# A four-layer graph network: one pair of edge groups in ten of passes 3 and 4 summed through a weighted matrix on TensorE

### What does this kernel compute?

```python
def _rgcn_conv(x, src, dst, edge_type, edge_weight, W, root, bias):
    xj = x[src]
    m = jnp.zeros((xj.shape[0], W.shape[2]), dtype=x.dtype)
    for r in range(W.shape[0]):                     # 4 relations
        mask = (edge_type == r).astype(x.dtype)[:, None]
        m = m + mask * (xj @ W[r])
    m = m * edge_weight[:, None]
    out = jax.ops.segment_sum(m, dst, num_segments=x.shape[0])
    return out + x @ root + bias
...
h = jax.nn.relu(_rgcn_conv(x, src, dst, edge_type, ew, W1, root1, b1))
h = _rgcn_conv(h, src, dst, edge_type, ew, W2, root2, b2)
return h
```

### What does the change do?

Of the 104 pairs of a pass, the pairs 10, 20, ..., 100 (ten) are no longer gathered. For each tile of such a pair a matrix A is built that has a row for each node and, for each of 4 relations and 12 places of destination, a column; an entry is the summed weight of the edges from that node. VectorE writes two kinds of one-hot (`late_lo`, by the source's low bits and weighted, and `late_code`), TensorE multiplies them into A (`unit_fill`), ScalarE empties the banks into `late_a`, and TensorE multiplies A by the node rows (`unit_use`) and the sums by the relations' weights. The weight is cut into three bf16 pieces. The work of a pair is cut into ten units, one ahead of and behind each pair h below 100: a unit is four tiles by ten of the 50 blocks of nodes. The gather buffers go from six to four, the result banks from three to two. Pass 3 also keeps its results as rows (`h1`), with two more transposes for each block, and spreads a block's steps over more pairs.

```diff
-LATE, LATE_HOTS, LATE_BANKS, LATE_LAG, NODE_LAG = 6, 4, 3, 2, 3
+LATE, LATE_HOTS, LATE_BANKS, LATE_LAG, NODE_LAG = 4, 4, 2, 2, 5
+PERIOD = 10
+D_PAIRS = range(PERIOD, PAIRS, PERIOD)
+G_PAIRS = [h for h in range(PAIRS) if h not in D_PAIRS]
+TW = 12
+D_COLS = len(D_PAIRS) * PU
+RANGES = 5
+RHI = NT // RANGES
+CW = RELS * TW
+PIECES = 3
+D_UNITS = len(D_PAIRS) * 2 * RANGES
+TAKES = D_UNITS * U + D_UNITS // RANGES
...
+        late_a = [x.rearrange("p (u t c) -> p u t c", u=U, t=RHI)
+                  for x in (work[:, 7680:7680 + U * RHI * CW], w_both[:, 0:U * RHI * CW])]
+        CODE = RHI * CW // 2
+        late_code = [x[:, at:at + CODE].bitcast(BF16)
+                     for x, at, n in ((work, 3072, 3), (work, 9600, 2), (work, 4864, 2), (src_hi, 0, 1))
+                     for at in range(at, at + n * CODE, CODE)]
+        late_lo = sb("late_lo", [P, 2, U * PIECES, P], BF16)
...
-                n = (p - 3) * PAIRS + h
+            for i, h in enumerate(G_PAIRS):
+                n = (p - 3) * len(G_PAIRS) + i
                 if n >= LATE:
-                    pool.wait_ge(late_seg, n - LATE + 1)
+                    pool.wait_ge(late_seg, seg_of(n - LATE))
                     pool.sem_inc(gate, 1)
                 for o in range(2):
                     fetch(pool, p, 2 * h + o, late_gat[n % LATE][:, o * U:(o + 1) * U, :], late_gathered[n % LATE])
...
+            if p == 3:
+                dense_setup(dve)
...
+                if h in D_PAIRS:
+                    places[h] = load_bases(dve, PAIRS + D_PAIRS.index(h) * PU)
...
+                    if h - LATE_LAG in D_PAIRS:
+                        for c in range(PU):
+                            there = acc[:, 0, bass.ds(places[h - LATE_LAG][c], TW)]
+                            ins = dve.tensor_tensor(there, there, into[:, c * TW:(c + 1) * TW], ALU.add)
+                            if c + 1 < PU:
+                                done(dve, ins)
+                        ins.then_inc(late_added, 1)
+                    else:
+                        there = acc[:, 0, bass.ds(at[h - LATE_LAG], PAIR_WIN)]
+                        dve.tensor_tensor(there, there, into[:, 0:PAIR_WIN], ALU.add).then_inc(late_added, 1)
                     node(dve, h - LATE_LAG)
+                if h < D_UNITS:
+                    unit_codes(dve, p, h)
...
+        def unit_codes(dve, p, k):
+            n = (p - 3) * D_UNITS + k
+            pair, part = divmod(k, 2 * RANGES)
+            o, hr = divmod(part, RANGES)
+            if n >= 2:
+                dve.wait_ge(a_filled, FILLS_BEFORE + (n - 1) * U)
+            first = pair * PU + o * U
+            if hr == 0:
+                for u in range(U):
+                    for i in range(PIECES):
+                        dve.tensor_scalar(late_lo[:, n // RANGES % 2, u * PIECES + i, :], iota_b[:, :],
+                                          d_lo[:, first + u:first + u + 1], d_w[i][:, first + u:first + u + 1],
+                                          ALU.is_equal, ALU.mult)
+            for u in range(U):
+                ins = dve.tensor_scalar(late_code[n % 2 * U + u], late_iota, float(hr * RHI * CW), d_code[:, first + u:first + u + 1],
+                                        ALU.add, ALU.is_equal)
+            ins.then_inc(code_ready, 1)
+
+        def takes_before(p, k):
+            return TAKES_BEFORE + (p - 3) * TAKES + k * U + k // RANGES
+
+        def unit_take(p, k, copy, eng):
+            n = (p - 3) * D_UNITS + k
+            if k and k % RANGES == 0:
+                eng.wait_ge(a_used, USES_BEFORE + n)
+                copy(d_sum[:, (k // RANGES - 1) % 2, :], bank[D_BANK][:, 0:U * CW]).then_inc(a_taken, 1)
+            if k == D_UNITS:
+                return
+            if n >= 2:
+                eng.wait_ge(a_used, USES_BEFORE + n - 1)
+            for u in range(U):
+                eng.wait_ge(a_filled, FILLS_BEFORE + n * U + u + 1)
+                copy(late_a[n % 2][:, u, :, :].rearrange("p t c -> p (t c)"), bank[A_BANKS_AT[u % 2]][:, 0:RHI * CW]
+                     ).then_inc(a_taken, 1)
+
         def late_pe(pe, p, before, node):
             slow_pe(pe, p, before)
+            if p == 3:
+                pe.wait_ge(n2_step, len(UNITS) * 4)
+                pe.wait_ge(rel_emptied, emptied(0, BLKS))
+            else:
+                pe.wait_ge(rel_emptied, emptied(1, BLKS))
             for h in range(PAIRS):
-                n = (p - 3) * PAIRS + h
-                pe.wait_ge(late_gathered[n % LATE], (n // LATE + 1) * 16 * PU)
-                pe.wait_ge(late_ready, n + 1)
-                if n >= LATE_BANKS:
-                    pe.wait_ge(late_added, n - LATE_BANKS + 1)
-                for u in range(PU):
-                    mm = pe.matmul(bank[4 + n % LATE_BANKS][:, 0:PAIR_WIN], late_gat[n % LATE][:, u, :],
-                                   late_hot[:, n % LATE_HOTS, u * PAIR_WIN:(u + 1) * PAIR_WIN], start=(u == 0), stop=(u == PU - 1))
+                m = (p - 3) * PAIRS + h
+                if h < D_UNITS:
+                    unit_fill(pe, p, h)
+                if h in D_PAIRS:
+                    pe.wait_ge(a_taken, takes_before(p, h))
+                    pe.wait_ge(late_added, m - LATE_BANKS + 1)
+                    for o in range(2):
+                        sums = d_sum[:, o, :].rearrange("p (u r w) -> p u r w", u=U, r=RELS)
+                        for r in range(RELS):
+                            mm = pe.matmul(bank[4 + m % LATE_BANKS][:, o * U * TW:(o + 1) * U * TW].rearrange("p (u w) -> p u w", u=U),
+                                           w_rel[p - 3][:, r, :], sums[:, :, r, :], start=(r == 0), stop=(r == RELS - 1))
+                else:
+                    n = (p - 3) * len(G_PAIRS) + G_PAIRS.index(h)
+                    pe.wait_ge(late_gathered[n % LATE], (n // LATE + 1) * 16 * PU)
+                    pe.wait_ge(late_ready, n + 1)
+                    if m >= LATE_BANKS:
+                        pe.wait_ge(late_added, m - LATE_BANKS + 1)
+                    for u in range(PU):
+                        mm = pe.matmul(bank[4 + m % LATE_BANKS][:, 0:PAIR_WIN], late_gat[n % LATE][:, u, :],
+                                       late_hot[:, n % LATE_HOTS, u * PAIR_WIN:(u + 1) * PAIR_WIN], start=(u == 0), stop=(u == PU - 1))
                 mm.then_inc(late_seg, 1)
                 node(pe, h)
+                if h < D_UNITS:
+                    unit_use(pe, p, h)
             for h in range(PAIRS, PAIRS + NODE_LAG):
                 node(pe, h)
+
+
+        def unit_fill(pe, p, k):
+            n = (p - 3) * D_UNITS + k
+            pe.wait_ge(code_ready, CODES_BEFORE + n + 1)
+            for u in range(U):
+                if u >= 2:
+                    pe.wait_ge(a_taken, takes_before(p, k) + u - 1)
+                elif k:
+                    pe.wait_ge(a_taken, takes_before(p, k - 1) + u + 3)
+                for i in range(PIECES):
+                    mm = pe.matmul(bank[A_BANKS_AT[u % 2]][:, 0:RHI * CW], late_lo[:, n // RANGES % 2, u * PIECES + i, :],
+                                   late_code[n % 2 * U + u], start=(i == 0), stop=(i == PIECES - 1))
+                mm.then_inc(a_filled, 1)
+
+        def unit_use(pe, p, k):
+            n = (p - 3) * D_UNITS + k
+            pe.wait_ge(a_taken, takes_before(p, k) + U)
+            rows = X if p == 3 else h1
+            for t in range(RHI):
+                at = k % RANGES * RHI + t
+                mm = pe.matmul(bank[D_BANK][:, 0:U * CW].rearrange("p (u c) -> p u c", u=U), rows[:, at, :],
+                               late_a[n % 2][:, :, t, :], start=(at == 0), stop=(at == NT - 1))
+            mm.then_inc(a_used, 1)
...
+        def rel2_rest(pe, k):
+            pe.wait_ge(rel_emptied, emptied(1, k) + 2)
+            pe.matmul(bank[2][:, :], b_xT[:, P:2 * P], w_rel[1].rearrange("p r f -> p (r f)"),
+                      start=True, stop=True).then_inc(rel_mm, 1)
+            for j in range(BT):
+                mm = pe.transpose(bank[0][:, j * P:(j + 1) * P], b_xT[:, j * P:(j + 1) * P], ident[:, :])
+            mm.then_inc(rel_mm, 1)
...
-            for h in range(PAIRS + LATE_HOTS):
-                if h < PAIRS:
-                    n = (p - 3) * PAIRS + h
+            for h in range(PAIRS + LATE_HOTS + 2):
+                if h in G_PAIRS:
+                    n = (p - 3) * len(G_PAIRS) + G_PAIRS.index(h)
                     if n >= LATE_HOTS:
-                        act.wait_ge(late_seg, n - LATE_HOTS + 1)
+                        act.wait_ge(late_seg, seg_of(n - LATE_HOTS))
...
+                if 0 <= h - LATE_HOTS + 1 <= D_UNITS:
+                    unit_take(p, h - LATE_HOTS + 1, lambda to, x: act.activation(to, x, ACT.Copy), act)
                 if h == LATE_HOTS - 1:
                     first()
-                for k in due(h - LATE_HOTS, 0):
-                    node(k)
+                node(h - LATE_HOTS)
```

(121 more changed lines are left out.)

5 lines of the change are left out of this document (1 added, 4 removed).

### What does the profiler show before the change?

One profiled execution on the slowest core, in us unless ns is written; L12 is line 12 of the kernel. 1 busy time (PEld: TensorE's weight loads), 2 busy tenths in 40 slices (PEclk: granted clock), 3 DMA queues, 4 the chain that ended last, 5 costly groups with the idle time before them and its releaser, 6 DMA issues. The chain is left out here.

```text
span 5064.5 us, 57007 instructions
## 1 busy us (share of the span) xinstructions
PE 3000.2 (59%) x18556; PEld 2425.6 (48%) x18556; DVE 1500.4 (30%) x5844; ACT 1800.9 (36%) x4884; POOL 3002.3 (59%) x3155
## 2 busy tenths in 40 slices
PE   4888888888887889699962334333332333323333
PEld 3777777777774666466642233222232232323233
DVE  4676667667673222533320000000000000000000
ACT  0333333333341001311133545444453343534434
POOL 4565555556504665366646666666665666666665
PEclk7888898998898999799975555555555555555555
DMA  5555555555545655466631222221221111111111
GB/s 170 163 168 171 167 166 172 167 172 166 170 127 145 168 166 164 116 186 196 198 91 50 60 58 59 54 58 53 59 60 47 46 50 47 50 48 49 50 46 42
DMA packets 413114, 556.61 MB, mean 110 GB/s; under 512 B 67041, under 2 KB 287969, under 8 KB 412545
## 3 DMA queue, kind: packets, MB, share of 16 engines
q0 software_dynamic: 114112, 262.48, 19.1%
q1 hardware_dynamic: 277184, 264.23, 17.3%
q10 hardware_dynamic: 21506, 26.10, 1.5%
HBM read 450.01 MB, written 102.55 MB: 109 GB/s over the span
## 5 line engine op out<-in xcount | busy, mean ns | idle before, releaser
L528 POOL DMA_INDIRECT work<-table_rel,reli x1664 | 1571.9, 945 | 875.5 <-issue 501.5
L1123 PE MATMUL bank<-work 128*128 128x72 f32 x3328 | 688.9, 374 | 1071.7 <-issue 1006.5
L1123 PEld LDWEIGHTS bank<-work 128*128 128x128 f32 x3328 | 665.4, 292 | 1097.5 <-issue 1035.4
L528 POOL DMA_INDIRECT work<-table_pre,srci x832 | 796.9, 958 | 555.2 <-issue 232.4
L1108 DVE TENSOR_TENSOR acc<-acc,bank 128x72 f32 x208 | 47.8, 230 | 2305.7 <-remote 1920.0
L1915 ACT ACTIVATE work<-work,ew,src_lo 128x72 f32<-128x72 f32 x1664 | 584.9, 433 | 308.7 <-remote 216.8
L1910 ACT ACTIVATE work<-iota,local 128x72 f32<-128x72 f32 x1664 | 445.9, 342 | 619.4 <-remote 474.7
L856 ACT ACTIVATE X<-bank 128x468 f16<-128x468 f32 (+1 forms) x520 | 276.2, 545 | 722.9 <-PE bank L801 395.0
L764 PE MATMUL bank<-w1a,work 128*128 128x256 f32 x1664 | 497.2, 426 | 39.9 <-issue 22.4
L1062 PE MATMUL bank<-work,acc 128*128 128x360 f16 x2574 | 473.8, 330 | 58.0 <-issue 25.9
L528 POOL DMA_INDIRECT work<-table_mean,srci x312 | 303.5, 973 | 237.2 <-issue 85.0
(11 more groups left out here) (264 smaller groups left out, 3075.7 us busy)
## 6 DMA issues: line engine op xcount, KB each, us to landing
work<-adj SPq DMA_DIRECT2D x104, 720.0 KB
adj<-X SPq DMA_DIRECT2D x130, 450.0 KB
work<-ea_cols SPq DMA_DIRECT2D x208, 256.0 KB
work<-adj SPq DMA_DIRECT2D x52, 810.0 KB
work<-table_rel,reli POOLq DMA_INDIRECT x1664
work<-table_pre,srci POOLq DMA_INDIRECT x832
table_rel<-work ACTq DMA_DIRECT2D x25, 512.0 KB
table_rel<-work SPq DMA_DIRECT2D x25, 512.0 KB
```

The source lines that it names most:

```text
L528: pool.indirect_dma_start(into[:, u, :], None, tables[p], bass.IndirectOffsetOnAxis(ap=idx_of(p)[:, t:t + 1].bitcast(U32), axis=0)).then_i ...
L1123: mm = pe.matmul(bank[4 + n % LATE_BANKS][:, 0:PAIR_WIN], late_gat[n % LATE][:, u, :], late_hot[:, n % LATE_HOTS, u * PAIR_WIN:(u + 1) * P ...
```

### How fast was the old version?

| | us |
|---|---|
| median of 3 runs | 5058.91 (5056.05 to 5066.01) |
| the profiled execution, its time | 5066.48 |
| the profiled execution, its span | 5064.5 |
| TensorE matmuls busy in the span | 3000.2 (59%) |
| GpSimd busy in the span | 3002.3 (59%) |
| ScalarE busy in the span | 1800.9 (36%) |
| VectorE busy in the span | 1500.4 (30%) |

### What was predicted before the run?

TensorE was to bound passes 3 and 4 in place of GpSimd: about 2130 us of work, busy 84%, makes about 2535 us, 90 more than now. Predicted 5150 us, range 4900 to 5450.

### What happened to the run time?

Slower: a run takes 6.0% more time than it did.

| | before | after |
|---|---|---|
| median, us | 5059.77 (5047.75 to 5067.13, 10 runs) | 5373.35 (5331.17 to 5420.40, 9 runs) |
| the profiled execution: time, span | 5066.48, 5064.5 | 5327.28, 5325.2 |
| TensorE busy in the span | 3000.2 (59%) | 4086.5 (77%) |
| GpSimd busy in the span | 3002.3 (59%) | 2875.0 (54%) |

The ratio is 1.0604, 95% interval 1.0577 to 1.0631; it is of the fast runs alone and leaves out the slowest one after the change, while the medians above, of all, lie 314 us apart. The profiled execution was the fastest after the change and is 261 us longer than the one before.

The account below looks back on a forecast made before the run.

Parts of the forecast that it names:

- its side: Whole kernel, faster or slower: slower 0.59, faster 0.36, the same 0.05.
- dropping 160 gives back about 235 us: Passes 3 and 4: 160 gathers fewer at 1.47 us each give back about 235 us if the pace holds.
- TensorE's work about trebles and the bound moves to it: Passes 3 and 4: TensorE's work trebles to about 2130 us, and the bound moves from GpSimd to TensorE.
- The price: TensorE's work in passes 3 and 4, priced from the busier passes at clock 0.89: about 2130 us.
- The fills: TensorE in the units: 12 fills of 480 columns, 2.9 us a unit; two hundred units, put at 580 us.
- the uses: TensorE in the units: 10 fp32 uses of 192 columns, two records each, 4.8 us a unit; put at 960 us.
- the 72-column matmuls: TensorE's matmuls for the 188 gathered pairs that stay: 188 x 16 x 0.135, about 410 us.
- the node work: TensorE's node work in passes 3 and 4: about 100 us.
- at 84% the two passes last about 2535 us: Passes 3 and 4: TensorE's 2130 us of work, at 84% busy, takes about 2535 us, 90 more than now.
- the hand-over of the matrix banks between TensorE and ScalarE: Waits the units bring: the third fill waits until ScalarE has emptied the first bank, 0.56 us.
- the clock would be near that of the busy passes (0.89): TensorE's prices in passes 3 and 4 are taken from the busier passes, where the clock was 0.89.
- ScalarE and VectorE have room: Passes 3 and 4: neither bounds; ScalarE is busy 237 of 500 us and gets 2.3 us more a pair.

### Why the size of the forecast was wrong, and its side right by luck

The main cause: in passes 3 and 4 TensorE is held up while GpSimd issues gathers, and the change put TensorE on the path. TensorE and ScalarE with the new units, but with one gather a pair, need 1848 us for passes 3 and 4 (1856 with plain loads issued by SyncE). The gathers without the units need 2219. Together they need 2700 us, 481 more than the longer of the two. Against the 2435 of the kernel before, fewer gathers gave back 216 and their joint running took 481: 265 us more, against 261 over the whole span of the profiled executions.

- That the kernel before goes at 1.47 us a gather, and that dropping 160 gives back about 235 us: right. With the units left out the kernel measured 0.956 of before, 216 us less in these passes.
- That TensorE's work about trebles and the bound moves to it: it grew 2.3 times, from 823 to 1904 us, and the bound did move, as GpSimd waits 640 us for TensorE where it waited 59. The price was too high, 2130 us forecast against 1904. The fills were put at 580 us and came to 667, the uses at 960 and came to 750, the 72-column matmuls at 410 and came to 445, the relation products at 80 and came to 55, and the node work at 100 and came to about 140. These overlap, so that they add up to more than the 1904.
- **The step that failed** is "at 84% the two passes last about 2535 us". TensorE was busy 71% of the time, and 2700 us passed. The 84% was taken from the passes 0 to 2 and the waits were laid on the hand-over of the matrix banks between TensorE and ScalarE. The hand-over is small: with one gather a pair the idle time before the fills was 198 us (0.99 a unit), with all gathers 775. The 577 us between them came with the gathers, beside which TensorE's signals come late: in one wait followed in the trace, 10.6 us after the recorded end of the matmul, and for 48 of 164 recorded signals of finished units 4 us or more, against 1 of 201 with one gather a pair. With the 263 us by which the same matmuls took longer (below), the 577 make 840 of the 852 us that the gathers cost. With one gather a pair TensorE was busy 89% (1641 of 1848).
- The side was right by luck. The price of the work was 226 us too high, and that hid part of the missing waits: with the measured 1904 us the forecast's 84% gives 2267 us, 168 less than the kernel before, and so a faster kernel.
- What could have warned: in the kernel before, TensorE already sat 1006 us idle by "issue" before its 72-column matmuls, waiting for nothing that the profile shows, 459 us of it in single steps of 1.5 to 3 us. The forecast counted that as spare time. The passes that gave the 84% could not warn: gathers ran there at the same rate (one per 1.79 us, against 1.80), and TensorE had 95 us of waits of 4 us or more in 2400, against 589 in 2700.
- That the clock would be near that of the busy passes (0.89): only partly. It was 0.82 with the gathers and 0.98 with one gather a pair, where the same instructions took 263 us less. Behind a wait of 10.3 us the granted clock was 0.50 in place of 1.00, and three fill records took 1.38 us, as long as six had taken before it.
- That ScalarE and VectorE have room: not contradicted. Giving the copies to VectorE made the kernel slower (ratio 1.070). Two gather buffers for four (1.049) and gathers issued in fours (1.050) left most of the loss.

That TensorE's hold-up comes with GpSimd's gathers, and not with their bytes, is shown (ratios 0.884 with seven in eight gone and 0.886 with all replaced by plain loads, against 1.060). What the two engines contend for, and why passes 0 to 2 show so little of it, was not found.

### What carries over to other kernels?

Work moved from a pacing engine to an idle one has to be priced at the rate the idle engine has while the first one runs, and in the same stretch of the kernel: here the rate of another stretch, with as many gathers, was too good. Idle time marked "issue", in which an engine steps slowly with nothing to wait for, is not sure capacity. How much of it can be had is for a run to show: without the 1006 us TensorE could have been busy 59% of these passes at most, and it was 71%. And before laying a long wait on the engine that ended it, look whether that engine had itself been waiting; the cheapest test is to leave the suspected neighbour's work out and see whether the wait goes.

### What did the runs show of the hardware?

- In passes 3 and 4 gathers issued by GpSimd hold TensorE up: the same 10,072 TensorE records took 2700 us with 1504 gathers beside them and 1848 with 188, 852 us for 1316 gathers or 0.65 us each. In a hold-up the signals of matmuls come late (10.6 us after the recorded end in the one followed in the trace) and then all at once (three signals in 0.11 us).
- The price is not general: in passes 0 to 2 TensorE was idle 409 us in all beside 1340 gathers, at most 0.31 us each.
- Bunching is of little matter: with rows of 8 or 16 gathers the ratio to before was 1.060, with rows of four 1.050.
- Plain loads of 64 KB from SyncE, 1504 of them at 63 GB/s, cost TensorE nothing that shows: 1641 us busy with them as with one gather a pair, and 1856 against 1848 us for the two passes.
- A wait of ten microseconds costs twice, as idle time and in the clock: the granted clock was 1.00 before the one of 10.3 us and 0.50 behind it. Over passes 3 and 4 it was 0.82 with the hold-ups, and TensorE's busy time was 263 us longer than at 0.98.
